# Attention on TensorE by pairs of key chunks

## What was changed

TensorE goes through the slots two at a time. It makes both scores of a pair, then the values that are due (as a rule two chunks, never across the end of a head group), then the misc steps of the first slot, the units of both slots and the misc steps of the second. `probs` has four buffers in place of three, `score` keeps two and `masked` three. VectorE and ScalarE still go slot by slot, but what they take of the misc steps and units of a slot now stands behind the masked addition or the exponential of the slot after it. VectorE's copy of `pv` comes behind the masked addition of the second slot of the pair in which the last values of the group were made. Some units and steps have other slots. The diff, without the parts that only move the exact attempt's steps:

```diff
-UP_SLOTS = [15, 18, 19, 20, 21, 21, 22, 22]
+UP_SLOTS = [15, 16, 17, 18, 19, 20, 21, 22]
-MIXED_SLOTS = [24, 24, 28, 30, 32, 33, 34, 34, 36, 38, 39, 40, 41, 41, 45, 47]
+MIXED_SLOTS = [24, 25, 28, 30, 32, 33, 34, 35, 36, 38, 39, 40, 41, 43, 45, 47]
 BUFFERS = 3
+PROBS = 4
+AHEAD = 2
...
-    during = [(0, "maskT", 0, 5), (2, "maskT", 0, 6), (3, "v", 0, 1), (3, "v", 0, 2), (3, "v", 0, 3),
-              (4, "oT", -1, 3), (5, "ctxT", 1, 0), (6, "onT", -1, 0), (7, "ctxT", 1, 1), (8, "wo", -1, 0),
-              (9, "ctxT", 1, 2), (10, "ctxT", 1, 3), (11, "kT", 1, 0), (12, "xnT", -1, 0), (13, "kT", 1, 1),
-              (14, "gate", -1, 0), (15, "kT", 1, 3), (16, "kT", 1, 2), (18, "oT", 0, 0), (25, "combT", -1, 0),
...
+    during = [(0, "maskT", 0, 5), (1, "v", 0, 1), (2, "maskT", 0, 6), (3, "v", 0, 2), (4, "oT", -1, 3), (5, "v", 0, 3),
+              (6, "onT", -1, 0), (7, "ctxT", 1, 0), (8, "wo", -1, 0), (9, "ctxT", 1, 1), (10, "ctxT", 1, 2),
+              (11, "ctxT", 1, 3), (12, "xnT", -1, 0), (13, "kT", 1, 0), (14, "gate", -1, 0), (15, "kT", 1, 1),
+              (16, "kT", 1, 2), (17, "kT", 1, 3), (18, "oT", 0, 0), (25, "combT", -1, 0), (27, "b2", -1, 0),
...
+    values_in, given = [], 0
+    for g in range(0, B * SLOTS, 2):
+        due = max(given, g - AHEAD + 1)
+        ends = [n for n in range(given, due) if n % NCH == NCH - 1]
+        due = ends[0] + 1 if ends else due
+        values_in.append(range(given, due))
+        given = due
+    values_left = range(given, B * SLOTS)
+    taken_at = {2 * i + 1: n // NCH for i, tiles in enumerate(values_in) for n in tiles if n % NCH == NCH - 1}
...
-        probs = sb("probs", [P, BUFFERS, 4 * S])
+        probs = sb("probs", [P, PROBS, 4 * S])
...
-                    for slot in range(SLOTS):
-                        g = b * SLOTS + slot
-                        for step in at_slot[b, slot]:
+                    for first in range(0, SLOTS, 2):
...
+                        for slot in (first, first + 1):
...
+                            scores(b, slot // NCH, slot % NCH)
+                        for g in values_in[(b * SLOTS + first) // 2]:
+                            values(g)
+                        for step in at_slot[b, first]:
                             misc_step(*step)
...
-                        scores(b, slot // NCH, slot % NCH)
-                        if g >= LAG:
-                            values(g - LAG)
-                        for fb, unit in units_in(b, slot):
-                            ffn_unit(fb, unit)
+                        for slot in (first, first + 1):
+                            for fb, unit in units_in(b, slot):
+                                ffn_unit(fb, unit)
+                        for step in at_slot[b, first + 1]:
+                            misc_step(*step)
...
-                    if g >= NB:
-                        act.wait_ge(pv_done, g - NB + 1)
+                    if g >= PROBS:
+                        act.wait_ge(pv_done, g - PROBS + 1)
...
-                        for step in at_slot[b, slot]:
-                            misc_step(*step)
                         if b * SLOTS + slot > 0:
-                            exps(b * SLOTS + slot - 1)
...
+                            take(*divmod(b * SLOTS + slot - 1, SLOTS))
...
+                        exps(b * SLOTS + slot)
...
-                        if slot % NCH == LAG and g > LAG:
-                            take_values(g // NCH - 1)
-                        for step in at_slot[b, slot]:
-                            misc_step(*step)
...
                         add_mask(g)
+                        if g in taken_at:
+                            take_values(taken_at[g])
+                        if g > 0:
+                            take(*divmod(g - 1, SLOTS))
...
-                        for fb, unit in units_in(b, slot):
-                            take_unit(fb, unit)
```

More of the change, by code:

```diff
@@ L86, in layer @@
     first_batch = [(0, "maskT", 0, 3), (1, "maskT", 0, 4), (2, "maskT", 0, 5), (3, "maskT", 0, 6), (13, "kT", 1, 0),
-                   (16, "kT", 1, 1), (19, "kT", 1, 2), (21, "kT", 1, 3), (27, "simT", 0, 0), (29, "WpT", 0, 0),
+                   (16, "kT", 1, 1), (19, "kT", 1, 2), (21, "kT", 1, 3), (27, "simT", 0, 0), (30, "WpT", 0, 0),
                    (32, "WpSim", 0, 0)]
-    during = [(0, "maskT", 0, 5), (2, "maskT", 0, 6), (3, "v", 0, 1), (3, "v", 0, 2), (3, "v", 0, 3),
-              (4, "oT", -1, 3), (5, "ctxT", 1, 0), (6, "onT", -1, 0), (7, "ctxT", 1, 1), (8, "wo", -1, 0),
-              (9, "ctxT", 1, 2), (10, "ctxT", 1, 3), (11, "kT", 1, 0), (12, "xnT", -1, 0), (13, "kT", 1, 1),
-              (14, "gate", -1, 0), (15, "kT", 1, 3), (16, "kT", 1, 2), (18, "oT", 0, 0), (25, "combT", -1, 0),
-              (27, "b2", -1, 0), (29, "shift", 1, 0), (31, "oT", 0, 1), (42, "maskT", 1, 0), (43, "maskT", 1, 1),
-              (45, "oT", 0, 2), (46, "maskT", 1, 2), (47, "v", 1, 0), (48, "maskT", 1, 3), (50, "maskT", 1, 4)]
+    during = [(0, "maskT", 0, 5), (1, "v", 0, 1), (2, "maskT", 0, 6), (3, "v", 0, 2), (4, "oT", -1, 3), (5, "v", 0, 3),
+              (6, "onT", -1, 0), (7, "ctxT", 1, 0), (8, "wo", -1, 0), (9, "ctxT", 1, 1), (10, "ctxT", 1, 2),
+              (11, "ctxT", 1, 3), (12, "xnT", -1, 0), (13, "kT", 1, 0), (14, "gate", -1, 0), (15, "kT", 1, 1),
+              (16, "kT", 1, 2), (17, "kT", 1, 3), (18, "oT", 0, 0), (25, "combT", -1, 0), (27, "b2", -1, 0),
+              (29, "shift", 1, 0), (31, "oT", 0, 1), (42, "maskT", 1, 0), (43, "maskT", 1, 1), (45, "oT", 0, 2),
+              (46, "maskT", 1, 2), (47, "v", 1, 0), (48, "maskT", 1, 3), (50, "maskT", 1, 4)]
     after = [("oT", B - 1, 3), ("onT", B - 1, 0), ("wo", B - 1, 0), ("xnT", B - 1, 0), ("gate", B - 1, 0),
@@ L246, in attempt @@
             NB = BUFFERS - 1 if exact else BUFFERS
-            LAG = NB
             top_rows = masked[:, BUFFERS - 1, :]
             steps = list(before)
-            at_slot = {(b, slot): [] for b in range(B) for slot in range(SLOTS)}
+            at_slot = {(b, slot): [] for b in range(B) for slot in range(-1, SLOTS)}
             for b in range(B):
@@ L255, in attempt @@
                 if exact:
-                    planned = [(0 if s[1] == "maskT" and s[2] == 0 else s[0],) + s[1:] for s in planned]
+                    planned = [(-1 if s[1] == "maskT" and s[2] == 0 else s[0],) + s[1:] for s in planned]
                 for slot, kind, rel, part in sorted(planned):
@@ L690, in values @@
                         last = nc.tensor.matmul(pv[32 * j:32 * j + HD + 1, 0:S], vals[0:k, ch, 4 * hg + j, :],
-                                                probs[0:k, g % NB, at:at + S], start=(ch == 0),
+                                                probs[0:k, g % PROBS, at:at + S], start=(ch == 0),
                                                 stop=(ch == NCH - 1), tile_position=(0, 32 * j))
@@ L730, in _ @@
                 for b in range(B):
-                    for slot in range(SLOTS):
-                        g = b * SLOTS + slot
-                        for step in at_slot[b, slot]:
-                            misc_step(*step)
-                        if exact and slot % NCH == 0:
-                            largest(b, slot // NCH)
-                        scores(b, slot // NCH, slot % NCH)
-                        if g >= LAG:
-                            values(g - LAG)
-                        for fb, unit in units_in(b, slot):
-                            ffn_unit(fb, unit)
-                for g in range(B * SLOTS - LAG, B * SLOTS):
+                    for first in range(0, SLOTS, 2):
+                        if first == 0:
+                            for step in at_slot[b, -1]:
+                                misc_step(*step)
+                        for slot in (first, first + 1):
+                            if exact and slot % NCH == 0:
+                                largest(b, slot // NCH)
+                            scores(b, slot // NCH, slot % NCH)
+                        for g in values_in[(b * SLOTS + first) // 2]:
+                            values(g)
+                        for step in at_slot[b, first]:
+                            misc_step(*step)
+                        for slot in (first, first + 1):
+                            for fb, unit in units_in(b, slot):
+                                ffn_unit(fb, unit)
+                        for step in at_slot[b, first + 1]:
+                            misc_step(*step)
+                for g in values_left:
                     values(g)
@@ L802, in exps @@
                     act.wait_ge(masked_done, g + 1)
-                    if g >= NB:
-                        act.wait_ge(pv_done, g - NB + 1)
-                    nc.scalar.activation(probs[0:k, g % NB, :], masked[0:k, g % NB, :], ACT.Exp).then_inc(exp_done, 1)
+                    if g >= PROBS:
+                        act.wait_ge(pv_done, g - PROBS + 1)
```

(27 more changed lines are left out.)

## What the kernel has to compute

```python
x = x + _L0_xattn_ref(_layernorm(x), ctx_1024, ctx_1024, mask, Wq, bq, Wk, bk, Wv, bv, Wo, bo)
# in it:
scores = jnp.einsum('bhqd,bhkd->bhqk', qh, kh) / jnp.sqrt(jnp.float32(D))
attn = jax.nn.softmax(scores + mask * -1000000000.0, axis=-1)
out = jnp.einsum('bhqk,bhkd->bhqd', attn, vh)

x = x + _L0_ffn_ref(_layernorm(x), Wp, sim_matrix, temperature, W1, b1, W2, b2)
# in it:
h = jax.nn.gelu(jnp.einsum('bsd,edf->ebsf', x, W1) + b1[:, None, None, :], approximate=False)
eo = jnp.einsum('ebsf,efd->ebsd', h, W2) + b2[:, None, None, :]
out = jnp.einsum('ebsd,bse->bsd', eo, comb)
```

## Where the time went without the edit

| | us |
|---|---|
| time, median of 3 (lowest, highest) | 497.01 (495.44, 497.85) |
| profiled execution: its time, its span | 495.02, 493.4 |
| TensorE matmuls busy (PE) | 409.7 (83%) |
| VectorE busy (DVE) | 386.6 (78%) |
| ScalarE busy (ACT) | 314.9 (64%) |
| masked addition, L1077 DVE, x208 | 246.9, mean 1217 ns |
| exponential, L806 ACT, x208 | 216.3, mean 1055 ns |
| values, L690 PE, x1664 | 134.9, mean 397 ns |
| score, L639 PE, x832 | 86.1, mean 287 ns |
| feed-forward matmuls, L719 and L709 PE | 73.1 and 68.6 |

### One profiled run, no edit

The page is one execution under the profiler, slowest core; times in us unless marked ns, Lnnn a source line. Parts: engine busy times, 40 slices in busy tenths (PEclk is TensorE's granted clock), DMA queues, the critical chain, the costliest instruction groups (busy, mean ns, idle before and its releaser), DMA issues.

```text
span 493.4 us, 9671 instructions
## 1 busy us (share of the span) xinstructions
PE 409.7 (83%) x3686; PEld 211.9 (43%) x3686; DVE 386.6 (78%) x590; ACT 314.9 (64%) x382; POOL 112.4 (23%) x149
## 2 busy tenths in 40 slices
PE   0733996789899949999999859998998899977893
PEld 0423321123433514554554514554554455365783
DVE  3582799899898997888688987888799988936332
ACT  1411796488688844769967935769867975853250
POOL 9299999400000441000000521000010000001000
PEclk9957699599999967999999968999999999989897
DMA  7024656832332023023312020023310000000000
GB/s 212 5 52 116 156 98 209 279 82 70 70 74 74 1 41 79 2 56 65 67 37 76 0 47 7 2 66 59 79 30 2 1 2 1 2 0 12 0 1 17
DMA packets 27698, 27.78 MB, mean 56 GB/s; under 512 B 6023, under 2 KB 21757, under 8 KB 27645
## 3 DMA queue, kind: packets, MB, share of 16 engines
q1 hardware_dynamic: 22492, 24.58, 20.4%
q0 software_dynamic: 3072, 1.59, 1.8%
q10 hardware_dynamic: 2080, 0.93, 0.7%
HBM read 15.04 MB, written 0.52 MB: 32 GB/s over the span
## 4 chain that ended last, share of the span: by engine, by line
PE 54%; DVE 22%; issue 12%; ACT 6%; POOL 2%; SPq 2%; DMA 1%; DVEq 0%; ACTq 0%; POOLq 0%
PE pv L690 13%; PE ffn L719 12%; DVE masked L1077 10%; PE ffn L709 9%; PE score L639 8%; POOL kstack L447 2%; PE misc L574 2%; ACT probs L806 2%; PE misc L558 2%; DVE hot L1052 2%; DVE hid L1149 2%; PE misc L565 1%; ACT hid L826 1%; SPq L380 1%; DVE kmax L900 1%
## 5 line engine op out<-in xcount | busy, mean ns | idle before, releaser
L1077 DVE TENSOR_TENSOR masked<-score,maskT 128x1024 f32<-128x1024 f32 (+1 forms) x208 | 246.9, 1217 | 25.2 <-PE score L639 13.2
L806 ACT ACTIVATE probs<-masked 128x1024 f32<-128x1024 f32 (+1 forms) x208 | 216.3, 1055 | 69.9 <-DVE masked L1077 65.8
L690 PE MATMUL pv<-probs,vals 128*9 128x256 f32 (+1 forms) x1664 | 134.9, 397 | 5.6 <-DVE osum L1140 3.1
L639 PE MATMUL score<-qstack,kstack 51*128 51x256 bf16 (+1 forms) x832 | 86.1, 287 | 7.8 <-DVE masked L1077 7.5
L719 PE MATMUL ffn<-w,hid 128*128 128x128 f32 x512 | 73.1, 294 | 2.1 <-DVE xs L1166 1.3
L719 PEld LDWEIGHTS ffn<-w,hid 128*128 128x128 f32 x512 | 64.5, 201 | 19.3 <-issue 13.9
L709 PE MATMUL ffn<-xn2T,w 128*128 128x256 f32 x256 | 68.6, 402 | 2.1 <-DVE hid L1149 2.0
L639 PEld LDWEIGHTS score<-qstack,kstack 51*128 51x128 bf16 (+1 forms) x832 | 24.8, 97 | 76.9 <-issue 50.1
L709 PEld LDWEIGHTS ffn<-xn2T,w 128*128 128x128 f32 x256 | 45.3, 193 | 25.5 <-issue 14.2
L492 POOL DMA_DIRECT2D qstack<-hid x96 | 52.3, 554 | 9.7 <-DVE hid L933 9.7
L509 POOL TENSOR_TENSOR rstd<-var_eps,minus_half 128x2 f32<-128x2 f32 x4 | 2.9, 713 | 219.4 <-DVE var_eps L1000 219.4
(11 more groups left out here) (161 smaller groups left out, 294.5 us busy)
## 6 DMA issues: line engine op xcount, KB each, us to landing
mask_nat<-in_mask_Bx1xSxS_ff_dram SPq DMA_DIRECT2D x24, 256.0 KB, 3.3
kstack<-kpart SPq DMA_DIRECT2D x64, 75.0 KB
kstack<-kpart SPq DMA_DIRECT2D x64, 50.0 KB
ctx_nat<-in_ctx_dram SPq DMA_DIRECT2D x4, 768.0 KB
w<-in_L_ffn_W_dram SPq DMA_DIRECT2D x1, 2048.0 KB, 8.3
kstack<-kpart SPq DMA_DIRECT2D x64, 25.0 KB
qstack<-hid POOLq DMA_DIRECT2D x96, 16.0 KB, 2.4
xs<-in_x_dram ACTq DMA_DIRECT2D x1, 512.0 KB, 7.3
```

The source lines that it names most:

```text
L639: last = nc.tensor.matmul(to[0:k, a * BANK + j * S:a * BANK + (j + 1) * S], kstack[rt, pair, ch * P:ch * P + k], qstack[rt, b, pair], star ...
L690: last = nc.tensor.matmul(pv[32 * j:32 * j + HD + 1, 0:S], vals[0:k, ch, 4 * hg + j, :], probs[0:k, g % NB, at:at + S], start=(ch == 0), s ...
L806: nc.scalar.activation(probs[0:k, g % NB, :], masked[0:k, g % NB, :], ACT.Exp).then_inc(exp_done, 1)
L1077: return nc.vector.tensor_tensor(masked[0:k, buffer, :].rearrange("p (h s) -> p h s", h=4), scores[0:k, :].rearrange("p (h s) -> p h s", h ...
```

## Expected

VectorE was taken to bound the first batch and TensorE, close to full, batches 1 to 3. From 497 us, 13 saved by fewer switches and 2 added for coarser waits gave 486 us, range 473 to 500.

## Measured

Slower: a run takes 3.3% more time than it did.

The changed kernel takes 513.5 us (median of five, 511.3 to 514.2) against 497.0: ratio 1.033, 95% interval 1.030 to 1.036. It is slower by 3.3%.

A forecast was written before the change was run, and what follows sets the result against it.

The forecast's parts named there:

- The price of a switch: TensorE changing kinds of work, batches 1 to 3: fixed 0.10 and 0.13 us per block, 0.33 us saved per pair.
- coarser waits: Second score of a pair waiting for the addition before it, values after 16 head groups for a copy: 2 us lost.
- The first batch gives nothing: Batch 0, no feed-forward units: its 26 pairs save nothing, since VectorE paces them.
- Half of the 26 us reaches the end: Batches 1 to 3, 78 pairs: of at most 26 us saved, 13 us count before VectorE and ScalarE take over.
- one slot per 1.13 us: First batch: masked addition releases TensorE's score at this pace, said to be the addition's own length.
- The way to the other side: Two score buffers leave VectorE without a score, some 0.3 us more idle per pair: 503 us; slower by over 0.5%: 0.15.

## Looking back

### Why the prediction was wrong

The kernel was predicted at 486 us, faster by 11; it took 513.5 us, slower by 16.5.

**The price of a switch** between the kinds of TensorE work was right. It was put at 0.33 us saved per pair, from blocks of scores and values at full and at half clock, with a guess of 0.10 for the units. Where two "up" units fill a pair, two slots took 3.86 us before and the pair takes 3.45. Scores give 0.10 of the 0.41 us and values 0.12, as computed, and the units 0.19. The Trainium skill says under "TensorEngine Tiling (Array Packing)", section "Tiling Modes", that changing the tiling mode drains the engine. The traces are in line with it, with 0.10 to 0.12 us for a change that pairs save; they show a price per block, and not that draining is its cause.

**The step that failed is the one after it**: "coarser waits" were priced at 2 us, from two waits only, the second score's and the copy of `pv`. The misc steps (transposes and projections, one in nearly every slot of a batch's first third, so two in a pair) were left out of the sum. Before, TensorE made such a step ahead of its slot's score, and it was taken ahead of that slot's addition or exponential, so the one PSUM bank that they share was free again by the next slot. After, the step stands behind the pair's scores and values and is taken behind the next slot's addition or exponential. At the first pairs of batch 1 TensorE waits 0.94 and 1.15 us for the bank at a pair's second step or the step after it, the scores stand behind that step, and VectorE idles 2.0 and 1.5 us.

That is the main cause of the outcome, and its largest single part that the runs show. From slot 0 of batch 0 to slot 14 of batch 1 the changed kernel loses 10.7 us; TensorE's idle time ahead of misc steps rose there from 4.9 to 15.9 us, and VectorE's in all from 9.9 to 21.2. With three PSUM banks for the misc steps up to slot 12 of batch 1, the changed kernel took 497.7 us, level with the kernel before on the same chip (ratio 1.000, 0.995 to 1.005). The kernel before gains from these banks too. With them in both kernels the change costs 3.0 us in that stretch in place of 10.7, so 7.7 of the 16.3 us by which the profiled span grew are the queue for the bank in that part alone. This is from one profile of each kernel. The medians are of the same order: the change costs 16.5 us with one bank and 6.7 with three (497.7 against 491.0, the latter from four executions that spread over 10 us). Whole spans give 9.4 us (15.2 gained against 5.8), of which 2.9 arose before slot 0, where the banks are not in use, and -1.2 behind slot 14.

**"The first batch gives nothing"** overlooked that it can lose. VectorE paces it, but only as long as a score is ready. Where only scores and values are made, in slots 34 to 42, it did give nothing: 9.4 us before and after. The changed kernel had lost 5.7 us by slot 48 of batch 0 and 10.1 by slot 14 of batch 1, where no feed-forward unit exists yet.

**"Half of the 26 us reaches the end"** held only in some slots. In slots 24 to 48 of batches 1 and 2, where units dominate, 0.33 us for each of 12 pairs is 4.0 us, and 1.5 and 2.3 us reached the time (45.3 to 43.8 and 45.1 to 42.8). In batch 3 the same slots lost 3.8 (38.9 to 42.7). Where VectorE has no slack, as from slot 48 of batch 0 to slot 14 of batch 1, little could: its 25.7 us of work stand in 27.6 us even at best. A small misreading stands beside it: one slot per 1.13 us was called the length of the masked addition, which is 1.22 us in the profile; successive additions overlap there.

**The way to the other side** that the prediction named, VectorE without a score while TensorE works through two slots, was the right symptom with the wrong cause. It was put down to the two score buffers, at 503 us; its own 0.3 us per pair over 78 pairs is 23 us, which on top of 486 makes 509. In slots 34 to 42 of batch 0 the same two buffers cost nothing. With the pairs undone and the rest kept, the kernel took 544.6 us, so with late taking the pairs repair part of the damage. With the pairs kept and results taken in their own slot it took 548.5 us, since VectorE then waits for TensorE's units between the two additions. Either half of the change alone costs about 50 us; together they cost 16.

**What stays open.** Behind slot 14 of batch 1 the changed kernel loses 6.1 of the 16.3 us, and 7.3 with the three banks in both kernels. There the feed-forward banks are in use and the misc steps have one bank again. TensorE's idle time ahead of them grew in this part from 8.4 to 14.5 us (without `combT`, which waits for its own input), and VectorE's idle time of all kinds from 73.0 to 81.6. That fits the same queue, but no run took it away there, and it need not cost as much where TensorE was the limit: from slot 48 of a batch to slot 14 of the next the kernel loses 4.4 us the first time, then 0.1 and 1.2.

Part of it is not the queue. From slot 14 to slot 20 of batches 1 and 2 the kernel loses 2.6 us each time. TensorE does more work there: the stretch from the score of slot 14 to that of slot 20 grew from 10.4 to 12.9 and 13.0 us, and it is busy in 12.3 of it in place of 10.1. The new tables put two "up" units more into these slots and a third key projection in a row with the others, and the new order puts the gate's matmuls behind the score. So 2.2 us of it is work moved to where TensorE was already full; its wait for the bank there is 0.6 to 0.7 us in place of 0.3. Slots 20 to 24 do not give it back (16.3 us before, 16.9 after). No run kept the old tables.

In slots 24 to 31 of batch 3 the kernel loses 4.0 us (12.3 to 16.3), with TensorE waiting up to 1.2 us for exponentials behind the GELUs, and 10.2 us at half clock that the kernel before did not have. The changed kernel with three banks does the same work there with 6.8 us at half clock and takes 15.1 us. By that rate, 1.2 us for 3.4 us at half clock, the clock would account for 3.5 of the 4.0 us; this is an estimate from one pair of profiles.

Over the whole span the mean granted clock is 0.903 against 0.922, that is 99 us at half clock (1.2 in place of 2.4 GHz) against 77 (twice the missing share of the span). 22 us more at half clock can cost up to 11 us of the 16.3, so the clock is no small part of how the loss comes about. The three banks bring it to 88 us, so it is a consequence of the stalls at least in part. Giving the pairs a free misc bank everywhere, or a third score buffer, was not tried: all eight PSUM banks are taken once the units run.

### What to carry to other kernels

When a reordering moves the taking of a result behind other work, list every buffer whose release hangs on that taking, and walk the tightest sequence of its users: here one PSUM bank, two steps in a pair. A saving on the busy engine counts only where its consumer has slack in the same stretch, and a stretch in which the change saves nothing can still lose. Keep the tables that place other work fixed while the order is changed, or the two effects mix. And test the parts of a joint change against each other before blaming one: here each alone cost three times as much as both (49 and 53 us against 16).

### What the runs showed of the hardware

Each block of one kind of matmul (scores in row tiles, values in column tiles) costs a fixed time beside its work: two scores in a row take 0.54 us against 0.64 for two apart, two chunks of values 0.98 against 1.10. That a lower granted clock would go with the small, frequent stalls at a bank was not expected: in the stretch from slot 48 of batch 0 to slot 14 of batch 1 it is 0.95 in the changed kernel and 1.00 in the kernel before and in both kernels with three banks.
